# Cross-attention: another order of TensorE's work in a block, and banks filled with the maxima by VectorE in ten of 26 blocks

## The diff under test

TensorE's order in a block was: maxima (even), even scores, odd scores, maxima (odd), two products with V, other work. It becomes: even scores, maxima (even), odd scores, two products with V, other work, maxima (odd). In a group's last block the odd maxima stand between the two products with V. In the blocks of `SEED_BLOCKS` (six in the first group of a head, four in the second) the even step is seeded too: VectorE copies the negative maxima into `sc[0]` behind its first reduction of the block before, and TensorE leaves its product of `ones` and `shift` out. The division at a group's end moves from block 1 to block 0 of the next group.

```diff
-DIVIDE_AT = 1
+DIVIDE_AT = 0
...
+SEED_BLOCKS = [[1, 3, 6, 8, 10, 12], [1, 9, 11, 12]]
...
 def is_seeded(step):
 
-    return step > 1 and step % 2 == 1
+    s, half = step % STEPS, step // STEPS % HALVES
+    return step > 1 and (s % 2 == 1 or s // 2 in SEED_BLOCKS[half])
+
+
+EVEN_SEEDS = [step for step in range(0, N_STEPS, 2) if is_seeded(step)]
...
+        seeded_even = sem("seeded_even")
...
             def scores(step):
                 g = step // STEPS
                 if is_seeded(step):
-                    pe.wait_ge(seeded, step // 2)
+                    if step % 2 == 1:
+                        pe.wait_ge(seeded, step // 2)
+                    else:
+                        pe.wait_ge(seeded_even, EVEN_SEEDS.index(step) + 1)
                     product(step, 0, q_hi, False)
                     product(step, 1, q_hi, False)
                     product(step, 0, q_lo, False).then_inc(sc_ready, 1)
...
                     m = pe.matmul(sc[step % 2][:, a, :], ones[half_rows(a), :], shift[half_rows(a), g % 2, :],
-                                  start=False, stop=step != 1, skip_group_check=True)
+                                  start=False, stop=False, skip_group_check=True)
...
+                scores(2 * block_n)
                 if not final:
                     max_pair(g + 1, 2 * b)
-                scores(2 * block_n)
                 scores(2 * block_n + 1)
-                if not final:
-                    max_pair(g + 1, 2 * b + 1)
                 if block_n == 1:
                     pe.wait_ge(v_lo_pool, by_pool(len(V_TILES)))
                     pe.wait_ge(ones_ready, 4)
                     pe.wait_ge(tail_ready, 2)
                 if block_n > 0:
                     p_times_v(2 * block_n - 2)
+                if not final and b == BLOCKS - 1:
+                    max_pair(g + 1, 2 * b + 1)
+                if block_n > 0:
                     p_times_v(2 * block_n - 1)
...
                 if b == MAX_ROWS_AT and not final:
                     minus_max_rows(g + 1)
+                if not final and b < BLOCKS - 1:
+                    max_pair(g + 1, 2 * b + 1)
...
+            def seed(step):
+
+                g = step // STEPS
+                if step % STEPS == 2:
+                    dve.wait_ge(bank_free, USE["ROWS", g] + 1)
+                dve.wait_ge(p_ready, step - 1)
+                dve.tensor_copy(sc[0][:, :, :],
+                                shift[:, g % 2:g % 2 + 1, :].broadcast_to([P, 2, QG])).then_inc(seeded_even, 1)
...
                 if not final:
                     reduce_max(g + 1, 2 * b)
+                if b + 1 in SEED_BLOCKS[half]:
+                    seed(2 * block_n + 2)
                 if b == DIVIDE_AT and g > 0:
                     divide(g - 1)
```

## The computation

```python
def _L0_xattn_ref(x, context, Wq, Wk, Wv, Wo, bo):
    q = (x @ Wq).reshape(B, Nq, H, D)
    k = (context @ Wk).reshape(B, Nkv, H, D)
    v = (context @ Wv).reshape(B, Nkv, H, D)
    sim = jnp.einsum('bihd,bjhd->bhij', q, k) * SCALE
    attn = jax.nn.softmax(sim, axis=-1)
    out = jnp.einsum('bhij,bjhd->bihd', attn, v).reshape(B, Nq, H * D)
    return out @ Wo + bo
...
x = x + _L0_xattn_ref(_layernorm(x, axis=-1), ctx_768, ...)
x = x + _L0_ffn_ref(_layernorm(x, axis=-1), ...)
```

## Baseline

| what | value |
|---|---|
| time, median of 3 runs | 945.9 us (940.65 to 946.97) |
| the profiled execution's own time | 938.82 us |
| its span | 937.0 us |
| TensorE (PE) busy | 883.5 us, 94% |
| GpSimd (POOL) busy | 828.5 us, 88% |
| ScalarE (ACT) busy | 722.9 us, 77% |
| VectorE (DVE) busy | 600.8 us, 64% |
| TensorE in the chain that ended last | 76% |
| granted TensorE clock, mean | 0.989 of full speed |

### Its profile

One profiled execution on the slowest core, in us unless ns is written; L12 is line 12 of the kernel. 1 busy time (PEld: TensorE's weight loads), 2 busy tenths in 40 slices (PEclk: granted clock), 3 DMA queues, 4 the chain that ended last, 5 costly groups with the idle time before them and its releaser, 6 DMA issues.

```text
span 937.0 us, 31286 instructions
## 1 busy us (share of the span) xinstructions
PE 883.5 (94%) x14304; PEld 531.7 (57%) x14335; DVE 600.8 (64%) x634; ACT 722.9 (77%) x813; POOL 828.5 (88%) x467
## 2 busy tenths in 40 slices
PE   6788999999999999999999999999999999999984
PEld 3333655656566656666566666666565666666551
DVE  4776766676666667676766667666766667673414
ACT  5788877787887778787887878787777877787853
POOL 6698988999899988999899989998999988999980
PEclk8999999999999999999999999999999999999997
DMA  8000000000000000000000000000000000000000
GB/s 205 1 1 2 2 2 2 2 2 2 3 2 2 2 2 2 2 2 3 1 3 2 2 2 2 2 3 2 2 2 2 2 2 2 25 3 2 2 1 23
DMA packets 8012, 7.86 MB, mean 8 GB/s; under 512 B 1416, under 2 KB 6792, under 8 KB 7880
## 3 DMA queue, kind: packets, MB, share of 16 engines
q1 hardware_dynamic: 7448, 4.67, 2.0%
q10 hardware_dynamic: 432, 1.18, 0.4%
HBM read 5.33 MB, written 0.52 MB: 6 GB/s over the span
## 4 chain that ended last, share of the span: by engine, by line
PE 76%; POOL 8%; DVE 7%; ACT 6%; issue 1%; DMA 1%; ACTq 0%; DVEq 0%; POOLq 0%
PE sc L629 23%; PE accs L664 11%; PE mx L508 10%; PE accs L666 9%; PE accs L669 9%; POOL prob_lo L430 8%; DVE part_max L1086 4%; PE sc L650 4%; ACT V L855 2%; PE accs L492 2%; ACT sc L922 2%; ACT prob L862 1%; PE accs L496 1%; PE accs L494 1%; ACT shift L914 1%
## 5 line engine op out<-in xcount | busy, mean ns | idle before, releaser
L430 POOL TENSOR_TENSOR prob_lo<-prob 128x1024 bf16<-128x1024 f32 (+1 forms) x416 | 763.3, 1863 | 63.3 <-ACT prob L903 60.1
L1086 DVE TENSOR_REDUCE part_max<-mx 128x1 f32<-128x1024 f32 x363 | 443.7, 1222 | 226.3 <-PE mx L508 225.9
L903 ACT ACTIVATE prob<-sc 128x1024 f32<-128x1024 f32 (+1 forms) x416 | 397.9, 1006 | 130.3 <-PE sc L650 129.9
L664 PE MATMUL accs<-V,prob 128*128 128x65 bf16 x3264 | 306.1, 193 | 7.6 <-POOL prob_lo L430 5.2
L666 PE MATMUL accs<-V,prob 128*128 128x64 bf16 x3264 | 304.2, 194 | 0.0
L664 PEld LDWEIGHTS accs<-V,prob 128*128 128x128 bf16 x3264 | 228.1, 98 | 63.4 <-issue 37.7
L629 PE MATMUL sc<-q_hi,K 64*128 64x512 bf16 x1632 | 248.8, 378 | 8.2 <-ACT sc L922 8.2
L666 PEld LDWEIGHTS accs<-V,prob 128*128 128x128 bf16 x3264 | 232.2, 97 | 0.0
L669 PE MATMUL accs<-V,prob_lo 128*128 128x65 bf16 x3264 | 231.3, 193 | 0.0
L922 ACT CAST sc<-shift 128x1024 f32<-128x1024 bf16 (+1 forms) x207 | 203.6, 984 | 6.6
L629 PE MATMUL sc<-q_lo,K 64*128 64x512 bf16 x816 | 158.3, 377 | 0.0
(11 more groups left out here) (230 smaller groups left out, 501.0 us busy)
## 6 DMA issues: line engine op xcount, KB each, us to landing
V<-in_ctx_dram ACTq DMA_DIRECT2D x3, 384.0 KB, 6.5
V<-in_ctx_dram SPq DMA_DIRECT2D x3, 384.0 KB, 8.3
V<-in_x_dram SPq DMA_DIRECT2D x2, 256.0 KB, 7.3
K<-in_L_xattn_Wo_dram SPq DMA_DIRECT2D x2, 256.0 KB, 9.5
ctx_lo<-in_x_dram SPq DMA_DIRECT2D x1, 512.0 KB, 4.1
V<-in_L_xattn_Wq_dram SPq DMA_DIRECT2D x1, 256.0 KB, 7.6
out_dram<-xnT_lo SPq DMA_DIRECT2D x1, 256.0 KB, 2.3
out_dram<-V SPq DMA_DIRECT2D x1, 256.0 KB, 2.3
```

The source lines that it names most:

```text
L430: pool.tensor_tensor(prob_lo[:, s, :], prob[:, s, :], prob_hi[:, s, :], ALU.subtract).then_inc(lo_pool, 1)
L664: pe.matmul(acc4[:, qt, :], hi, V[:, off:off + DH + 1], start=t == 0 and qt == 0, stop=False, skip_group_check=True)
L903: act.activation(prob[:, slots(step), :], sc[step % 2][:, 0:len(tiles_of(step)), :], ACT.Exp, scale=SCALE).then_inc(p_ready, 1)
L1086: return dve.tensor_reduce(part_max[:, qts[0], piece:piece + 1], b[:, :, :], AX.XY, ALU.max)
```

## Forecast, written ahead of the run

TensorE was taken to bound the main loop; 94 us for stands, perhaps 8 more for division and late copies, about 12 returned, made net +90 us, somewhat less with overlap: 1032 us, range 1000 to 1052.

## Timing with the edit

Slower: a run takes 12.9% more time than it did.

The changed kernel takes 1063.1 us (median; 1061.3 to 1069.8) against 943.4 us for the kernel before on the same chip. The ratio is 1.129, with a 95% interval from 1.125 to 1.133: 120 us or 13% slower.

A forecast was written before the change was run, and what follows sets the result against it.

The forecast's parts named there:

- What bounds the loop: Main loop: TensorE bounds it, busy for 103.2 of 105 us over 26 blocks at the full clock.
- The step that foresaw this wait: On mx, one buffer: the next product waits for VectorE's reduction, so starts lie at least about 1.7 us apart.
- a filled bank only lengthens the stand: Plain blocks: the 0.22 us product taken off TensorE becomes standing; filled or unfilled, both kinds take 4.2 us.
- the length of a block with a stand: Plain block: 1.7 + 0.22 + 0.65 + 1.6 = 4.2 us against 3.65; 180 x 0.52 = 94 us.
- The stand itself: TensorE between a block's last maxima and the next block's first: idle 0.83 us, or 0.6 us unfilled.
- The corrections: Whole kernel: later division, late copies add perhaps 8 us; vanished idle time, last group's filled banks return about 12; overlap somewhat less.
- The other side: Main loop: TensorE's stand is hidden and removed products count in full, 946 - 18 = 928 us; faster by over 1%: 4%.

## Review

### Why the prediction had the direction right and the size wrong

The prediction was 1032 us, with a range from 1000 to 1052; the kernel took 1063, which is 31 us more. The wait that costs the time was foreseen, and what a block with that wait takes was summed too low.

**What bounds the loop.** The prediction said that TensorE does, busy for 103.2 of 105 us. That held for the kernel before. After the change the loop is bound by a chain of two engines, with TensorE idle for 112 us of 900.

**The main cause: the rough scores have one buffer, and the new order leaves too little work around its round trip.** The kernel computes rough scores of the next group of queries in the buffer `mx`, and TensorE may write it again only when VectorE has reduced it to maxima. Before, scores of two steps lay between one pair of writes and products with V between the other, and reductions started 1.73 and 1.90 us apart (the prediction had read 1.8 and 1.85). Now only one step's scores lie between a block's last maxima and the next block's first, 0.65 us, or 0.87 where TensorE adds the maxima itself, and the round trip takes 1.71 us. The old order had cleared it by 0.02 us on one side. So TensorE stands idle once in each of 180 blocks: 101 us in all by its waits, 3.5 us ahead of the same products before. With the new order and the earlier division but no copy the kernel took 1061.2 us. With VectorE's reduction halved in the changed kernel it took 963.9 us. With the reduction cut to a quarter the stand was gone, and the kernel took 943.6 us without the filled banks, against 940.3 us for the kernel before beside it. The step that foresaw this wait was right, and so were its 1.7 us.

Of the round trip, 0.43 us pass from the start of the products on `mx` to the start of the reduction, and 0.39 of them are the pair of products itself. The Trainium skill, "TensorE: Matmul & The Clock Gate", section "Single matmul latency", gives (398 + N)/2.4 ns at the full clock for one bf16 product on the full array, which makes an estimate of 379 ns for N = 512. The trace agrees, with 0.38 us for one of these 64-row products.

**That a filled bank only lengthens the stand** was right. Where VectorE copies the maxima into a bank of scores, TensorE leaves a product of 0.22 us out. Plain blocks took 4.26 to 4.27 us filled or not, and with no bank filled the kernel took 1061.2 us in place of 1063.1, which is within the noise. Only with the stand nearly gone (a quarter of the reduction) did the 80 removed products show, as 9 us.

**The step that failed: the length of a block with a stand.** The prediction summed 1.7 us for the round trip, 0.22 for the pair of products on `mx`, 0.65 for scores and 1.6 for products with V, 4.2 us in all, and set it against 3.65 us for a block before: 0.52 us more a block, 94 us. Measured were 4.26 against 3.63, or 0.63 us more, 113 us over the same 180 blocks. TensorE's starts in a plain block after the change, and those at the same place of a block before, show what was missing:

```profile
428.91 0.39 PE L514 MATMUL mx<-K,q_hi 64*128 64x512 bf16 x2
...
429.79 0.38 PE L659 MATMUL sc<-shift,ones 64*128 64x512 bf16 x2
430.63 0.39 PE L514 MATMUL mx<-K,q_hi 64*128 64x512 bf16 x2 [0.46 <-DVE part_max L1098]
430.85 0.60 PE L635 MATMUL sc<-q_hi,K 64*128 64x512 bf16 x4
...
431.60 0.20 PE L673 MATMUL accs<-V,prob 128*128 128x65 bf16 x1
...
433.17 0.39 PE L514 MATMUL mx<-K,q_hi 64*128 64x512 bf16 x2
```
```profile
414.06 0.38 PE L508 MATMUL mx<-K,q_hi 64*128 64x512 bf16 x2
414.37 0.21 PE L664 MATMUL accs<-V,prob 128*128 128x65 bf16 x1
```

From start to start they are 1.72 us of round trip, 0.22 for the pair on `mx`, 0.75 for the scores and 1.57 for the products with V, 4.26 in all. Three terms held. The fourth, the scores, was 0.10 us short: this is what passes in addition where TensorE goes from 64-row to 128-row products, and the prediction had no term for it. The kernel before has it as well, ahead of its products with V, where the pair on `mx` takes 0.31 us in place of 0.22 (414.06 to 414.37). But there the block's length was taken whole from the trace. Its pieces at the prediction's prices, 0.22 + 0.65 + 0.22 + 0.65 + 0.22 + 1.6, make 3.56 us and not 3.65. Whoever prices a block before and after a change must add up both from the same list of terms. Over 180 blocks 0.10 us are 18 of the 19 us that this sum fell short.

The stand itself was sized well: 0.6 us in a block without a filled bank. At the spacing of an unbroken stream TensorE would have started on `mx` at 430.01, 0.22 us behind 429.79; it started 0.62 us later. The profile shows 0.46 us of idle time there, as it counts from the end of the product before, which lasts 0.38 us. So the idle time leaves out 0.16 us a stand, 29 us over 180, and 76 filled banks in these blocks save 0.22 us each, 17 us: 101 + 29 - 17 = 113 us, which is what the blocks grew by.

**The corrections were wrong as well.** 12 us were deducted, for idle time of before that would vanish and for the last group's filled banks, and 4 more for overlap with other work. The profile shows 2.8 us less ahead of and behind the fifteen groups (from 162.4 to 159.6 us of the span) and no net gain inside them. 8 us were added for the division and late copies. In fact no cost of the copies shows, and the end of a group grew by 0.5 to 0.65 us, about 9 us over 15 groups, for another reason: the next group's first maxima now come behind its first scores (2.1 us after the group's last reduction instead of 1.45 or 1.58). The sum as measured is 113 + 9 - 3 = 119 us. The two profiled executions lie 122.5 us apart, the medians 120. Of the 3 us left, about 2 fell in the first group of queries, and what they are is open.

**The other side,** 928 us if the stand were hidden and all removed products counted, is what the kernel with the reduction cut to a quarter came near to, with 934.4 us. It wasn't absurd but needed a round trip of 0.9 us where the changed kernel has 1.71.

### What to carry to other kernels

For each single buffer that two engines pass back and forth, add up the round trip (0.43 us from the product's start to the reduction's, 1.23 us of reduction and 0.05 us back, here) and compare it with the work that the program's order puts between two uses, on the side where it puts least. Two uses a block that TensorE's own work sets 1.73 and 1.90 us apart cost nothing; where that work puts 2.55 us on one side and 1.08 on the other, the same round trip costs 0.63 us a block. Work taken off an engine is worth something only where the engine doesn't wait right behind it, and putting maxima between products of another shape to gain distance has a price of its own, 0.21 us a block here. The Trainium skill, "Perfetto Trace Analysis", section "Matmuls", advises to rotate independent groups of products through different PSUM banks so that the reading of one overlaps the next one's products. No run here shows what a second `mx` buffer would give; the kernel holds all eight banks with the buffers that it has.

### What the runs showed of the hardware

- A change between 64-row and 128-row products costs time on TensorE: six products of scores took 0.75 us instead of 0.65 where products with V came right behind them (from start to start, in the changed kernel), and 0.75 instead of 0.65 where products with V came right ahead of them (in the chain of waits, with the second maxima between the two products with V). With the second maxima put between the two products with V, which is one more change to and fro, a block was 0.21 us longer (3.84 against 3.63). The Trainium skill, "TensorEngine Tiling (Array Packing)", section "Key Properties", says that changing the tiling mode drains TensorE. The trace agrees in that each change takes time, about 0.10 us.
- VectorE's operations overlap at their ends: the reduction takes 1.22 us, and an operation queued behind it starts 1.14 us after the reduction's start (431.06 to 432.20).
- VectorE's copy of 128x1024 bf16 into PSUM as f32 took 1.22 us, ScalarE's 1.02.
- GpSimd's subtraction of 128x1024 took 1.89 us in the loop of the kernel before and of the one whose reductions read a quarter alike, though VectorE's busy time in the whole kernel fell from 601 to 397 us.
